# Gated messages: row addition moved from TensorE to VectorE, gelu in two operations, running sums as one scan

## The chip, the cores and the metric

The kernel runs on one core of one Trainium2 chip, as a single launch. The metric is the device time of that core in microseconds (us). Its engines are TensorE (PE, with its weight loads shown as PEld), VectorE (DVE), ScalarE (ACT), GpSimd (POOL) and SyncE (SP, which here only issues transfers).

## The reference, cut to what matters

Four graph layers over 6250 nodes with 96 features and 200000 edges, sorted by destination. The change touches the third one only, the gated messages:

```python
edge_input = jnp.concatenate([x[src], edge_attr], axis=-1)          # 96 + 32 features
messages = _gelu(edge_input @ mW1 + mb1) @ mW2 + mb2
gates = jax.nn.sigmoid(_gelu(edge_input @ gW1 + gb1) @ gW2 + gb2)   # one number for an edge
aggregated = jax.ops.segment_sum(messages * gates, dst, num_segments=x.shape[0])
```

The parts `x @ mW1[:96] + mb1` and `x @ gW1[:96] + gb1` depend on the node alone. They stand in a table of 192 numbers for a node (`table_mg`) before this stage begins. For each edge there is left: fetch the table row of its source, add `edge_attr @ [mW1[96:], gW1[96:]]`, take gelu, make the gate, weigh the 96 message features with it, and add up by destination.

## The kernel before

The stage is `sum_pass`, written once for each engine; the order of instructions on each engine is the order in which they are written, and semaphores tie the engines together. The edges lie as 128 chunks of consecutive edges (one for each partition) and are worked through in 112 batches (`BATCHES`) of `U` = 14 edges for each partition, with two halves of every buffer (`h = n % 2`).

What one batch n takes:

- SP loads the edge features of the batch into `EA[h]` (line 555, `load_batch`) and later stores the running sums `R[h]` to `run_m` in DRAM (line 562).
- POOL issues 14 indirect DMAs (`gather`, line 718), each of which fetches one table row of 192 floats for every partition into `G[h]`. The indices `sources` lie in SBUF. Before batch k it waits until the rows of batch k - 2, which lay in the same half, have been read (`hidden_ready`).
- PE multiplies the edge features into seven PSUM banks `p_h[0..6]` of 384 columns, two edges each (line 1098), as soon as gelu has read the bank for the batch before (`gelu_done`). When all 14 rows have landed (`rows_landed`) it adds them with seven products by the identity into the same banks (line 1104), and signals `hidden_ready` after each. Every f32 product appears in the trace as two MATMUL records.
- ACT takes gelu from each bank into `A[h]` (line 1434, seven operations), and later the sigmoid of 14 logits (line 1426). Each of the two functions needs its own table, so there are two table loads in a batch.
- DVE multiplies the gate half of `A` with the gate weights, which lie in PSUM (line 1936), reduces to 14 logits (line 1939), multiplies the message half with the gates, also in PSUM (line 1941), copies the gates beside them (line 1942), and then makes the running sums: 14 steps of 97 features, `R[j] = R[j-1] * keep + M[j]` (line 1962), each waiting for the one before. `keep` is 1 where an edge has the same destination as the edge before it and 0 where a new destination begins.

After the last batch POOL gathers, for each node, the running sum at its last edge (`AGG` from `run_m`), and the node update follows. Stages before it (graph convolutions) and after it (attention) are not touched.

## Time and profile before

| | us |
|---|---|
| median of 3 runs (lowest, highest) | 6086.19 (6077.7, 6109.3) |
| profiled execution, its own time | 6112.66 |
| its span | 6110.9 |
| busy in the span: PE / DVE / ACT / POOL | 4875.4 / 3646.4 / 2464.4 / 2867.0 |
| DMA, mean over the span | 124 GB/s |

The span is the time from the first to the last recorded instruction of the profiled execution. Busy time adds up an engine's instructions, and says nothing of whether somebody waited for them. The stage of the gated messages runs from the first gather at 2034.5 us to the last store of running sums at about 4311 us, more than a third of the span.

### The profile page before, as it was taken

To read this page: it belongs to the slowest core of one execution; us is meant where nothing else is said; L and a number is where in the kernel's file an instruction comes from. 1 tells how busy PE (TensorE), PEld (TensorE's weight loads), DVE (VectorE), ACT (ScalarE), POOL (GpSimd) and SP (SyncE) were. 2 spreads that over 40 slices of the span, in tenths; PEclk is the share of its full clock that TensorE was granted. 3 is DMA by queue.
4 is the path that set the end of the run, shared out by engine and by line. 5 is a ranking of instruction groups with operands and counts; after the bars stand their busy time and mean duration, and the time that the engine had idled before them with its cause. 6 is when DMAs were issued, how large, how long until landed. Compare 5 with 4: busy or idle time off the path is not lost.

```text
span 6110.9 us, 91447 instructions
## 1 busy us (share of the span) xinstructions
PE 4875.4 (80%) x32823; PEld 2841.3 (46%) x32823; DVE 3646.4 (60%) x6102; ACT 2464.4 (40%) x4311; POOL 2867.0 (47%) x3038
## 2 busy tenths in 40 slices
PE   5888999999999665565656565565479999999999
PEld 3777777777777433232333333233333333333334
DVE  7999623242232444444444444444489999999996
ACT  5777300010000132232223333222267777777775
POOL 3000000000000366666666666666347777777776
PEclk9999999989999777777777777777689999999997
DMA  2333587858878334434443343333111111111110
GB/s 63 148 147 158 185 267 221 268 174 254 261 227 267 90 116 121 121 114 120 121 121 116 120 121 114 121 115 121 36 43 51 57 51 52 56 51 56 51 57 21
DMA packets 296257, 759.72 MB, mean 124 GB/s; under 512 B 81000, under 2 KB 183464, under 8 KB 289704
## 3 DMA queue, kind: packets, MB, share of 16 engines
q1 hardware_dynamic: 217352, 595.36, 30.3%
q0 software_dynamic: 78624, 160.79, 9.8%
q8 instruction: 154, 2.52, 0.2%
q14 instruction: 127, 1.04, 0.1%
HBM read 589.77 MB, written 166.22 MB: 124 GB/s over the span
## 4 chain that ended last, share of the span: by engine, by line
PE 49%; POOL 20%; DVE 10%; issue 10%; another core or an unknown queue 7%; ACT 2%; DVEq 1%; DMA 0%; SPq 0%; ACTq 0%; POOLq 0%
PE p_e L1066 19%; POOL GA L718 19%; PE p_e L1189 12%; PE p_tr L1202 10%; PE p_mm L1173 3%; DVE VA L1718 1%; DVE GA L1718 1%; PE p_mm L985 1%; DVE R L1718 1%; DVE GA L1720 1%; DVE R L1962 1%; DVE M L1718 1%; DVEq L1902 1%; PE p_tr L924 1%
## 5 line engine op out<-in xcount | busy, mean ns | idle before, releaser
L718 POOL DMA_INDIRECT GA<-table_mg,VA x1568 | 1487.9, 949 | 2151.1 <-DMA table_mg<-VA 1388.6
L2133 DVE TENSOR_TENSOR VA<-VA,p_mm 128x1024 f32<-128x1024 f32 (+1 forms) x1274 | 1418.4, 1156 | 158.3 <-POOL VA L817 144.6
L817 POOL TENSOR_SCALAR VA<-VA 128x1024 f32<-128x1024 f32 (+1 forms) x1274 | 1244.0, 995 | 440.1 <-ACT VA L1484 435.8
L1098 PE MATMUL p_e<-BD,EA 128*128 128x384 f32 x896 | 419.1, 619 | 603.3 <-ACT GA L1434 544.9
L1484 ACT ACTIVATE VA<-p_e 128x1024 f32<-128x1024 f32 (+1 forms) x637 | 622.1, 977 | 376.8 <-PE p_e L1189 376.7
L1936 DVE TENSOR_TENSOR M<-GA,p_mm 128x1344 f32<-128x1344 f32 x112 | 174.1, 1554 | 987.7 <-ACT GA L1434 845.9
L1202 PE MATMUL p_tr<-VA,GA 128*32 128x512 f32 (+1 forms) x5096 | 658.6, 591 | 0.1
L1066 PE MATMUL p_e<-GA 128*128 128x288 bf16 x4802 | 609.1, 287 | 0.0
L1066 PE MATMUL p_e<-GA,VA 128*128 128x288 bf16 x4802 | 608.7, 287 | 0.0
L1962 DVE SCALAR_TENSOR_TENSOR R<-R,keep,M 128x97 f32<-128x97 f32 x1568 | 511.5, 326 | 133.6 <-issue 20.0
L1104 PE MATMUL p_e<-GA,C 128*128 128x384 f32 x896 | 424.1, 631 | 208.0 <-DMA GA<-table_mg,VA 204.0
L1189 PE MATMUL p_e<-T,GA 32*128 32x512 f32 x3088 | 582.8, 641 | 2.2 <-ACT VA L1484 1.1
L1098 PEld LDWEIGHTS p_e<-BD,EA 128*128 128x128 f32 x896 | 206.9, 240 | 789.7 <-issue 667.2
L1899 DVE TENSOR_REDUCE VA<-p_e 128x288 f32 (+1 forms) x196 | 89.7, 458 | 736.9 <-PE p_e L1066 736.9
L1066 PEld LDWEIGHTS p_e<-GA 128*128 128x128 bf16 x4802 | 472.3, 98 | 120.9
L1434 ACT ACT_TABLE_LOAD x112 | 143.7, 1283 | 953.5 <-remote 749.6
L1066 PEld LDWEIGHTS p_e<-GA,VA 128*128 128x128 bf16 x4802 | 472.1, 98 | 120.7
L1377 ACT ACTIVATE hT<-p_tr 96x512 f32<-96x512 f32 (+1 forms) x104 | 58.3, 565 | 1008.7 <-PE p_tr L972 976.9
L1104 PEld LDWEIGHTS p_e<-GA,C 128*128 128x128 f32 x896 | 221.6, 253 | 400.5 <-DMA GA<-table_mg,VA 232.6
L1486 ACT ACTIVATE VA<-p_e 128x512 f32<-128x512 f32 (+1 forms) x637 | 361.3, 567 | 3.7 <-PE p_e L1189 3.7
L1202 PEld LDWEIGHTS p_tr<-VA,GA 128*32 128x32 f32 x5096 | 102.8, 110 | 455.2 <-DVE VA L2133 428.3
L743 POOL COPY EA<-R 128x128 f16 (+1 forms) x49 | 21.2, 434 | 503.9 <-DVE GA L1720 461.5
(235 smaller groups left out, 7393.7 us busy)
## 6 DMA issues: line engine op xcount, KB each, us to landing
GA<-adj SPq DMA_DIRECT2D x98, 800.0 KB, 4.7
VA<-adj SPq DMA_DIRECT2D x98, 800.0 KB, 4.7
run_m<-R SPq DMA_DIRECT2D x112, 700.0 KB
GA<-adj SPq DMA_DIRECT2D x98, 768.0 KB, 4.5
VA<-adj SPq DMA_DIRECT2D x98, 768.0 KB, 4.4
H<-adj SPq DMA_DIRECT2D x56, 896.0 KB, 5.1
adj<-GA SPq DMA_DIRECT2D x25, 1568.0 KB, 5.2
adj<-VA SPq DMA_DIRECT2D x24, 1568.0 KB, 5.2
```

Source lines behind the costliest of these rows:

```text
L718: pool.indirect_dma_start(out=to, out_offset=None, in_=of, in_offset=bass.IndirectOffsetOnAxis(ap=at, axis=0)).then_inc(s, 16)
L817: pool.tensor_scalar(e, e, HIGH, LOW, ALU.min, ALU.max).then_inc(clipped, 1)
L1066: mm = pe.matmul(p_e[b][:, 0:PARTS * D], blk[b][:, s * P:(s + 1) * P], parts[:, s, :, :].rearrange("p k f -> p (k f)"), start=s == 0, stop ...
L1098: mm = pe.matmul(p_h[k][0:CH, 0:4 * D], EA[:, h, k // 2, :], BD[:, 2 * (k % 2):2 * (k % 2) + 2, :, :].rearrange("p a b f -> p (a b f)"), s ...
L1104: pe.matmul(p_h[k][0:CH, 0:4 * D].rearrange("p (a f) -> p a f", a=2), C[0:CH, C_ID:C_ID + CH], G[0:CH, h, 2 * k:2 * k + 2, 0:2 * D], start ...
L1189: mm = pe.matmul(to[:, 0:across(b)], kT[rows, d * P:(d + 1) * P], qT[b][rows, 0:across(b)], start=True, stop=True, tile_position=(e * HW, 0))
L1202: mm = pe.matmul(p_sums[e * HW:(e + 1) * HW, 0:across(b)], Vt[:, d, e, :], slot[n % SLOTS][:, e, 0:across(b)], start=d == 0, stop=d == TIL ...
L1484: act.activation(e[:, 0:2, :], p_pair[:, :, 0:across(b)], ACT.Exp).then_inc(exps_ready, 1)
L1486: act.activation(e[:, 2, :], p_e[2][:, 0:across(b)], ACT.Exp).then_inc(exps_ready, 1)
L1718: dve.tensor_tensor(hots_lo[g // 2 % HOMES], lo_pairs.to_broadcast([P, 2 * SUBS, P // 2, 2]), here_lo[b][:, these, :, :].to_broadcast([P, ...
L1962: op = dve.scalar_tensor_tensor(out=R[:, h, j, 0:MW], in0=before, scalar=keep[:, step:step + 1], in1=M[:, j, 0:MW], op0=ALU.mult, op1=ALU.add)
L2133: dve.tensor_tensor(e, e, p_mm[n % 2][:, 0:across(b)].unsqueeze(1).to_broadcast([P, 2, across(b)]), ALU.mult).then_inc(weighed, 1)
```

## The change

`p_tr0`, `p_tr1`, `p_mm0`, `p_mm1` become slices of one PSUM tensor `p_front` of four banks, so that banks 0 to 3 of the batch (`p_four`) and banks 4 to 6 (`p_front`) can each be read by one instruction. A batch has two parts: edges 0 to 7 (1536 columns) and 8 to 13 (1152 columns).

- PE only makes the edge products, one set of four and one of three banks, and signals after each part. The products with the identity are gone. It waits for `rows_added` of the batch before, part by part.
- DVE adds the gathered rows to the banks (PSUM plus SBUF) and writes the sum to `A[h]`: two operations. It waits for the rows of the batch and for the edge products. POOL waits for these additions before it gathers into the half again.
- ACT takes gelu in place in `A`, from SBUF to SBUF: two operations in the place of seven. It also spreads `keep` over the 97 features for the scan (`keep_t`, line 1439 of the changed kernel), writes the gates into `gates_t`, a row of the tensor that the scan reads (SBUF, no longer PSUM), and copies the result of the scan, which lies feature by feature, back into `R` edge by edge (line 1444).
- DVE multiplies the gate half in place, copies the last running sum into the first place of each feature's row (line 1971), reduces, multiplies the messages with the gates (line 1975, both inputs now in SBUF), and makes all running sums with one `tensor_tensor_scan` over 97 x 15 = 1455 elements, both inputs in SBUF (line 1979).

```diff
@@ -299,17 +299,25 @@
-        p_tr = [ps(f"p_tr{k}", [P, 512]) for k in (0, 1)]
-        p_mm = [ps(f"p_mm{k}", [P, 512]) for k in (0, 1)]
+        p_front = ps("p_front", [P, 4, 512])
+        p_tr = [p_front[:, k, :] for k in (0, 1)]
+        p_mm = [p_front[:, 2 + k, :] for k in (0, 1)]
...
+        hid_p = [p[0:CH, 0:n, 0:4 * D].rearrange("p k (a f) -> p k a f", a=2) for p, n in ((p_four, 4), (p_front, BANKS - 4))]
...
+        part_of = [slice(0, 8), slice(8, U)]
+        by_edge = Mr[:, :, :].rearrange("p u f -> p (u f)")[:, 0:MW * (U + 1)]
+        gated_t = by_edge.rearrange("p (f u) -> p f u", f=MW)
+        gates_t = gated_t[:, D, 1:]
+        keep_f, run_f = (v_flat[0:CH, k * MW * (U + 1):(k + 1) * MW * (U + 1)] for k in (0, 1))
+        keep_t, run_t = (a.rearrange("p (f u) -> p f u", f=MW) for a in (keep_f, run_f))
@@ -551,14 +560,14 @@
-                        sp.wait_ge(edge_product, k - 1)
+                        sp.wait_ge(edge_product, 2 * (k - 1))
...
-                    sp.wait_ge(sums_ready[k % 2], k // 2 + 1)
+                    sp.wait_ge(sums_turned, k + 1)
@@ -752,7 +761,7 @@
-                    wait(pool, hidden_ready, BANKS * (k - 1))
+                    wait(pool, rows_added, 2 * (k - 1))
@@ -1092,19 +1101,15 @@
-                    for k in range(BANKS):
-
-                        wait(pe, gelu_done, BANKS * (n - 1) + k + 1)
-                        mm = pe.matmul(p_h[k][0:CH, 0:4 * D], EA[:, h, k // 2, :],
-                                       BD[:, 2 * (k % 2):2 * (k % 2) + 2, :, :].rearrange("p a b f -> p (a b f)"),
-                                       start=True, stop=False)
-                    mm.then_inc(edge_product, 1)
-                    pe.wait_ge(rows_landed[h], 16 * U * (n // 2 + 1))
-                    for k in range(BANKS):
-                        pe.matmul(p_h[k][0:CH, 0:4 * D].rearrange("p (a f) -> p a f", a=2), C[0:CH, C_ID:C_ID + CH],
-                                  G[0:CH, h, 2 * k:2 * k + 2, 0:2 * D], start=False, stop=True
-                                  ).then_inc(hidden_ready, 1)
+                    for part, banks in enumerate((range(0, 4), range(4, BANKS))):
+
+                        wait(pe, rows_added, 2 * (n - 1) + part + 1)
+                        for k in banks:
+                            mm = pe.matmul(p_h[k][0:CH, 0:4 * D], EA[:, h, k // 2, :],
+                                           BD[:, 2 * (k % 2):2 * (k % 2) + 2, :, :].rearrange("p a b f -> p (a b f)"),
+                                           start=True, stop=True)
+                        mm.then_inc(edge_product, 1)
@@ -1428,13 +1433,16 @@
-                    wait(act, sums_ready[h], n // 2)
-                    for k in range(BANKS):
-                        act.wait_ge(hidden_ready, BANKS * n + k + 1)
-                        act.activation(A[0:CH, h, 2 * k:2 * k + 2, :],
-                                       p_h[k][0:CH, 0:4 * D].rearrange("p (a f) -> p a f", a=2), ACT.Gelu
-                                       ).then_inc(gelu_done, 1)
-                    gate(n, gates)
+                    for part, of in enumerate(part_of):
+                        act.wait_ge(rows_added, 2 * n + part + 1)
+                        act.activation(A[0:CH, h, of, :], A[0:CH, h, of, :], ACT.Gelu).then_inc(gelu_done, 1)
+                    act.activation(keep_t[:, :, 1:], keep[:, U * n:U * (n + 1)].unsqueeze(1).to_broadcast([CH, MW, U]),
+                                   ACT.Copy).then_inc(gate_ready, 1)
+                    gate(n, gates_t)
+                    act.wait_ge(sums_made, n + 1)
+                    wait(act, sums_stored[h], 16 * (n // 2))
+                    act.activation(R[:, h, :, 0:MW], run_t[:, :, 1:].rearrange("p f u -> p u f"), ACT.Copy
+                                   ).then_inc(sums_turned, 1)
@@ -1946,22 +1954,29 @@
+                dve.memset(keep_t[:, :, 0:1], 0.0)
+                dve.memset(run_f, 0.0)
+                dve.drain()
                 for n in range(BATCHES):
                     h = n % 2
+                    dve.wait_ge(rows_landed[h], 16 * U * (n // 2 + 1))
+                    for part, of in enumerate(part_of):
+                        dve.wait_ge(edge_product, 2 * n + part + 1)
+                        dve.tensor_tensor(A[0:CH, h, of, :].rearrange("p (k a) f -> p k a f", a=2), hid_p[part],
+                                          G[0:CH, h, of, 0:2 * D].rearrange("p (k a) f -> p k a f", a=2), ALU.add
+                                          ).then_inc(rows_added, 1)
+                    dve.wait_ge(gelu_done, 2 * (n + 1))
+                    gate_part = A[0:CH, h, :, D:2 * D]
+                    dve.tensor_tensor(gate_part, gate_part, gate_row.unsqueeze(1).to_broadcast([CH, U, D]), ALU.mult)
+                    dve.tensor_copy(gated_t[:, :, 0:1], run_t[:, :, U:U + 1])
                     dve.drain()
-                    dve.wait_ge(gelu_done, BANKS * (n + 1))
-                    gated(n, A[0:CH, h, :, :], gate_row, gates)
-
-                    for j in range(U):
...
-                        op = dve.scalar_tensor_tensor(out=R[:, h, j, 0:MW], in0=before, scalar=keep[:, step:step + 1],
-                                                      in1=M[:, j, 0:MW], op0=ALU.mult, op1=ALU.add)
-                    op.then_inc(sums_ready[h], 1)
+                    dve.tensor_reduce(small[:, 0, 0:U], gate_part, AX_X, ALU.add).then_inc(logit_ready, 1)
+                    dve.wait_ge(gate_ready, 2 * (n + 1))
+                    dve.tensor_tensor(gated_t[:, 0:D, 1:].rearrange("p f u -> p u f"), A[0:CH, h, :, 0:D],
+                                      gates_t.unsqueeze(2).to_broadcast([CH, U, D]), ALU.mult)
+                    wait(dve, sums_turned, n)
+                    dve.drain()
+                    dve.tensor_tensor_scan(run_f, keep_f, by_edge, 0.0, ALU.mult, ALU.add).then_inc(sums_made, 1)
```

The order on two engines follows, at a batch in the middle of the stage. First VectorE before; `GA` holds the gathered rows and `A`, `M` the weighed messages, `R` the running sums, `p_mm` gates and gate weights in PSUM:

```order
L1936 TENSOR_TENSOR M<-GA,p_mm 128x14x96 [waits gelu_done]
L1939 TENSOR_REDUCE small<-M 128x14
L1941 TENSOR_TENSOR M<-GA,p_mm 128x14x96 [waits gate_ready]
L1942 COPY M<-p_mm 128x14
L1962 SCALAR_TENSOR_TENSOR R<-R,keep,M 128x97 [waits sums_stored0]
L1962 SCALAR_TENSOR_TENSOR R<-R,keep,M 128x97 x13
```

VectorE now (`VA` holds the spread `keep` and the running sums, `M` the scan's second input; the last row is the scan):

```order
L1965 TENSOR_TENSOR GA<-p_e,GA 128x1536 [waits edge_product,rows_landed1]
L1965 TENSOR_TENSOR GA<-p_front,GA 128x1152 [waits edge_product]
L1970 TENSOR_TENSOR GA<-GA,p_front 128x14x96 [waits gelu_done]
L1971 COPY M<-VA 128x97
L1973 TENSOR_REDUCE small<-GA 128x14
L1975 TENSOR_TENSOR M<-GA,M 128x14x96 [waits gate_ready]
L1979 SCALAR_TENSOR_TENSOR VA<-VA,M 128x1455 [waits sums_turned]
```

The wait for the rows has come to VectorE, and 18 instructions of a batch have become 7. On ScalarE before, one batch from the sigmoid's table load on:

```order
L1426 ACT_TABLE_LOAD
L1426 ACTIVATE p_mm<-small,sc 128x14 [waits logit_ready]
L1434 ACT_TABLE_LOAD [waits hidden_ready]
L1434 ACTIVATE GA<-p_e 128x384 [waits sums_ready0]
L1434 ACTIVATE GA<-p_e 128x384 [waits hidden_ready] x3
L1434 ACTIVATE GA<-p_tr 128x384 [waits hidden_ready] x2
L1434 ACTIVATE GA<-p_mm 128x384 [waits hidden_ready]
```

and now:

```order
L1431 ACT_TABLE_LOAD
L1431 ACTIVATE M<-small,sc 128x14 [waits logit_ready]
L1444 ACTIVATE R<-VA 128x14x97 [waits sums_made]
L1438 ACT_TABLE_LOAD
L1438 ACTIVATE GA<-GA 128x1536 [waits rows_added]
L1438 ACTIVATE GA<-GA 128x1152 [waits rows_added]
L1439 ACTIVATE VA<-keep 128x97x14
```

The wait ahead of gelu's table load has gone behind it, and two copies have come.

## Rows read from the trace of the kernel before

**Rows 1.** Page, part 4: the chain that ended last, shares by line.

```profile
PE p_e L1066 19%; POOL GA L718 19%; PE p_e L1189 12%; PE p_tr L1202 10%; PE p_mm L1173 3%; DVE VA L1718 1%; DVE GA L1718 1%; PE p_mm L985 1%; DVE R L1718 1%; DVE GA L1720 1%; DVE R L1962 1%; DVE M L1718 1%; DVEq L1902 1%; PE p_tr L924 1%
```

**Rows 2.** Busy times in the stage: busy (instructions) by engine, granted clock, DMA, GB/s.

```profile
2115.00:4290.00 2175.00, 1265.46 (x3048) 677.60 (x3049) 1013.96 (x1962) 631.61 (x1090) 1450.38 (x1529) 0.77 0.40 119
```

**Rows 3.** Groups by line, 2110 to 4280 us: busy, mean ns | idle before, releasers.

```profile
L718 POOL DMA_INDIRECT GA<-table_mg,VA x1529 | 1450.9, 949 | 719.8 <-issue 468.1 <-remote 251.6
L1962 DVE SCALAR_TENSOR_TENSOR R<-R,keep,M 128x97 f32<-128x97 f32 x1531 | 499.6, 326 | 130.7 <-issue 19.8
L1104 PE MATMUL p_e<-GA,C 128*128 128x384 f32 x872 | 415.9, 635 | 208.0 <-DMA GA<-table_mg,VA 204.0 <-issue 4.0
...
L1936 DVE TENSOR_TENSOR M<-GA,p_mm 128x1344 f32<-128x1344 f32 x109 | 169.4, 1554 | 975.0 <-ACT GA L1434 833.4 <-issue 139.0
...
L1939 DVE TENSOR_REDUCE small<-M 128x14 f32<-128x1344 f32 x109 | 169.3, 1553 | 8.0
```

**Rows 4.** Line 718 alone: ns min/median/max, first and last start.

```profile
L718 POOL DMA_INDIRECT GA<-table_mg,VA x1568: 942/949/1046, 2034.5 to 4283.9; - x196
```

**Rows 5.** Timeline of POOL, start of batch 2: start, length, what, [idle before <-releaser].

```profile
2100.69 0.95 POOL L718 DMA_INDIRECT GA<-table_mg,VA  x1 [31.34 <-PE p_mm L1104]
2101.94 0.95 POOL L718 DMA_INDIRECT GA<-table_mg,VA  x1 [0.30 <-issue]
```

**Rows 6.** Timeline, all engines, around a stop of POOL (batches 2 to 4).

```profile
2116.97 0.95 POOL L718 DMA_INDIRECT GA<-table_mg,VA  x1 [0.30 <-issue]
...
2119.66 5.23 PE L1104 MATMUL p_e<-GA,C 128*128 128x384 f32 x8 [5.70 <-DMA GA<-table_mg,VA]
...
2126.02 0.81 PE L1104 MATMUL p_mm<-GA,C 128*128 128x384 f32 x2
...
2134.53 0.95 POOL L718 DMA_INDIRECT GA<-table_mg,VA  x1 [0.30 <-issue]
2139.95 0.33 SPq L555 DMA_DIRECT2D EA<-in_edge_t  x1
2140.04 1.28 ACT L1434 ACT_TABLE_LOAD   x1 [24.67 <-remote]
2140.49 0.95 POOL L718 DMA_INDIRECT GA<-table_mg,VA  x1 [5.01 <-remote]
```

**Rows 7.** Timeline of DVE: an addition with one input in PSUM.

```profile
2066.85 0.56 DVE L1863 TENSOR_TENSOR T<-p_mm,B 128x384 f32<-128x384 f32 x1 [16.97 <-remote]
```

**Rows 8.** Groups by line, whole span: two activations of different width.

```profile
L1484 ACT ACTIVATE VA<-p_e 128x1024 f32<-128x1024 f32 (+1 forms) x637 | 622.1, 977 | 376.8 <-PE p_e L1189 376.7
L1486 ACT ACTIVATE VA<-p_e 128x512 f32<-128x512 f32 (+1 forms) x637 | 361.3, 567 | 3.7 <-PE p_e L1189 3.7
```

**Rows 9.** Timelines of POOL and DVE early in the program: gathers beside long DVE operations.

```profile
36.42 2.23 POOL L718 DMA_INDIRECT VA<-in_dst,small  x1 [12.22 <-DVE small L1600]
...
36.06 1.78 DVE L1602 TENSOR_TENSOR keep<-GA 128x1567 f32<-128x1567 int32 x1
...
86.87 1.63 POOL L718 DMA_INDIRECT VA<-in_src,small  x1 [0.30 <-issue]
88.80 1.63 POOL L718 DMA_INDIRECT VA<-in_src,small  x1 [0.30 <-issue]
...
85.58 4.03 DVE L1682 TENSOR_TENSOR GA<-EA 112x3584 f16<-112x3584 f16 x2
```

**Rows 10.** Timeline in the stage: a gather beside a DVE product with one input in PSUM.

```profile
3025.94 1.55 DVE L1936 TENSOR_TENSOR M<-GA,p_mm 128x1344 f32<-128x1344 f32 x1
...
3027.09 0.95 POOL L718 DMA_INDIRECT GA<-table_mg,VA  x1 [0.30 <-issue]
```

**Rows 11.** Timeline of DVE: the slowest kind of element in the trace.

```profile
45.71 0.46 DVE L1623 RECIPROCAL st<-st 128x49 f32<-128x49 f32 x1 [1.10 <-issue]
```

**Rows 12.** Timeline at the end of the stage: last steps, first gather of the sums.

```profile
4305.44 5.47 DVE L1962 SCALAR_TENSOR_TENSOR R<-R,keep,M 128x97 f32<-128x97 f32 x14
...
4314.94 0.95 POOL L718 DMA_INDIRECT VA<-run_m,ends  x1 [30.08 <-DMA run_m<-R]
```

12 lines of the change are left out of this document (4 added, 8 removed).

## Prediction, made before the changed kernel was run

> **What bounds the kernel now.** I read the chain that ended last first. It names POOL's gathers, line 718, with 19% of the span, as much as the largest PE group [rows 1]. The PE lines in it belong to other stages. So in this stage the thing to watch is when POOL issues, not how busy the others are: over 2175 us PE is busy 1265, DVE 1014, ACT 632 and POOL 1450 [rows 2].
>
> POOL has its own pace. A gather takes 0.949 us in the mean [rows 3], and two of them start 1.25 us apart when nobody is waited for [rows 5]. From the last gather of one batch (2116.97) to that of the next (2134.53) are 14 steps without a stop: 17.56 us, 1.254 each [rows 6]. From the first gather of batch 2 (2100.69) [rows 5] to the last gather start (4283.9) [rows 4] are 2183.2 us, 110 batches less one step: 1539 steps of 1.4186, or 19.86 us a batch. The difference of 2.3 us a batch, 253 us in all, is the 251.6 us that POOL idles until "remote" [rows 3]: stops of 3 to 5 us at the starts of about two batches in three.
>
> One stop can be read in full [rows 6]. The last gather of batch 2 ends at 2117.92, its rows have landed at 2119.66 (1.74 us later), and PE adds them until 2126.8. Yet ACT, which waits for that, starts gelu's table load only at 2140.04, SP loads edge features at 2139.95 and POOL goes on at 2140.49, all three together, 4.5 to 5 us after POOL's last gather has ended (2135.48). All three wait for semaphores that PE raises. So what PE has finished is seen late while POOL streams gathers, and POOL pays for it, since it waits for `hidden_ready`. Why it is late the trace doesn't say.
>
> **The change part by part.**
>
> *PE.* The seven products with the identity go: 14 of 28 records a batch, at 635 ns for the first banks [rows 3]. PE isn't what POOL lacks time for, so by themselves they give nothing. What counts is that POOL's release no longer hangs on a fresh PE signal. Rows land, DVE adds them and signals. The edge products for that were made after the additions of the batch before, some 9 us of work at most (14 records at 0.64) in a gap of 17.56, so their signal has about 7 us of room. I count the 2.3 us a batch as saved: minus 253 us. If it isn't, see the third rival.
>
> *DVE.* A product with one input in PSUM costs 0.56 us for 384 columns [rows 7] and 1.554 for 1344 [rows 3]: 0.165 plus 1.03 ns a column. The two additions (1536 and 1152 columns) are then 1.75 and 1.35. Product 1.55, reduction 1.55 [rows 3] and product 1.55 stay; the copy of 97 is about 0.27. The 14 steps of 326 ns (with their gaps 5.5 us [rows 3, 12]) become one scan of 1455 elements, an operation that the trace doesn't show. From below: as a plain two-input operation, 0.165 + 1455 x 1.03 ns = 1.66 us. From above: the slowest element in the trace is the reciprocal's, (0.46 - 0.165) / 49 = 6.0 ns [rows 11], which gives 8.9 us. I take 3.2 us: each element needs the result of the one before through a product and a sum, so two element times, 0.165 + 1455 x 2.06 ns. That is nearer to the plain row, whose two arithmetic steps aren't chained.
>
> The Trainium skill ("DVE: opcode table, instruction layouts, handler registers and perf-mode slots", section 6, Datapath and trigger behaviour) says that the built-in scan runs at half throughput. By it the scan would be 3.2 us, and by the nearest row 1.66. No row of before shows a scan.
>
> *ACT.* An activation costs 567 ns for 512 columns and 977 for 1024 [rows 8]: 0.16 plus 0.80 ns a column. Gelu is 1.39 and 1.08 us; the two new copies of 1358 elements are 1.25 each. Gelu's table load of 1.28 us [rows 6] stands behind the copy of the sums and no longer waits for the rows, so it is done before they land.
>
> *The chain of a batch.* From the landing: addition 1.75, gelu 1.39 and 1.08 behind it (the second addition lies beside), so 4.3; product 1.55, copy 0.27, reduction 1.55, gaps 0.3, sigmoid 0.35: the gated product starts at 8.3 and ends at 9.9, the scan ends at 13.2. The spreading of `keep` and the sigmoid's table load (1.25 + 1.28) lie beside product and reduction. 13.2 is under 17.56, so DVE waits for POOL and not POOL for DVE, and POOL's wait for the additions of two batches ago is long met.
>
> *What the change puts in POOL's way.* Early in the program long DVE operations with both inputs in SBUF run beside gathers [rows 9]. The gather at 36.42 takes 2.23 us in place of 0.94: it ends at 38.65, 0.81 after the DVE operation (36.06 + 1.78 = 37.84). The ones at 86.87 and 88.80 take 1.63 each and end 0.9 and 0.82 after the ends of two operations at about 87.6 and 89.61. So a gather that starts inside such an operation stands until its end. With one input in PSUM nothing of the sort is seen: 0.95 in the middle of line 1936 [rows 10]. Before, the stage has only the 14 short steps with both inputs in SBUF, and the longest gather is 1.046 us [rows 4]. Now the gated product (1.55; its gates have moved from PSUM to SBUF) and the scan (3.2) are such operations, once a batch each, while POOL streams. A gather begins every 1.254 us, so the first loses 1.55 - 0.63 = 0.92 us in the mean. After it the next gather begins 1.25 later, inside the scan, which has begun 0.1 after the product: 3.2 + 0.1 - 1.25 = 2.0. Together 2.9 us a batch, 2.3 to 3.5 by how the starts fall, all on POOL's own path.
>
> The Trainium skill bears on this ("SBUF — State Buffer", section Who interferes with whom). It says that a DVE instruction with two SBUF inputs contends with a GpSimd instruction that reads SBUF, and infers that making descriptors needs only the write side, so that such a `tensor_tensor` would not hold up a gather. By that inference the delay is 0; by the rows above, 2.9. The trace contradicts the inference for gathers whose indices lie in SBUF, and I go by the trace.
>
> *Sum.* A batch is 17.56 + 2.9 = 20.46 us against 19.86: 110 x 0.6 = plus 66 us. The end: from the end of the last gather to the first gather of sums POOL idles 30.08 us [rows 12], since two batches still had to be worked off. Now it is landing 1.74, chain 13.2, copy of the sums 1.25, and store and wait as before (4314.94 - 4310.91 = 4.0): 20.2, minus 10 us. At the start the first additions come about 3 us earlier than the products with the identity, minus 3. Together 6112.7 + 66 - 10 - 3 = 6166 for the profiled execution. The median of the runs is 26.5 us under the profiled time, so 6139 us.
>
> **The rivals.**
>
> *Scan at the plain rate, same blocking (ends faster).* The scan takes 1.66 us. Its share of the delay is 1.66 + 0.1 - 1.25 = 0.5, the batch 17.56 + 1.4 = 18.98: 110 x (-0.88) - 13 = -110, so 5976 us. For it: the row of the plain operation is a measured rate of this engine. Against: every element must wait for a product and a sum. It turns slower again once scan plus product hold gathers up by over 2.4 us a batch, which is at a scan of about 2.7 us.
>
> *No blocking in this stage (ends faster).* The gathers stay at 0.95, the batch is 17.56: -253 - 13 = -266, so 5820 us. For it: the 14 steps of before also have both inputs in SBUF and cost gathers at most 0.1 us [rows 4], and it is what the page's inference gives. Against: the steps hold the inputs for a tenth of a microsecond each, and the long operations of [rows 9] block every gather that meets them.
>
> *PE's signals still come late (slower).* The release of PE's signals only when POOL stops may not care which signal it is. Then the additions of DVE wait for `edge_product`, POOL comes to its own wait for the additions, and stops as before: 2.3 us a batch in addition to the blocking, 22.76 in all, 110 x 2.9 - 13 = +306, so 6392 us. For it: in [rows 6] SP too gets a signal of the edge products late, not ACT alone. Against: the signal now has some 7 us of room, and at about one batch start in three POOL went on without a stop even before. A scan much slower than 3.2 us ends in the same region.
>
> **How the numbers follow.** The forecast, half-rate scan with blocking, gets 0.46; scan at the plain rate 0.17; no blocking 0.12; late signals or a still slower scan 0.25. The likeliest gives 6139 us, with its own range 6070 to 6205 from the 2.3 to 3.5 us of delay. The range reaches down past the plain-rate scan to 5940 and leaves out the case without blocking (0.12); above it reaches to the late signals, 6400, and leaves out what exceeds them, the reciprocal's rate for the scan among it. Faster or slower by over 0.5% is what can be told from no change, 30 us. Faster: 0.12 + 0.17 + 0.01 of the forecast's lower edge = 0.30. Within: 0.15, from the lower third of the forecast (6056 to 6117). Slower: 0.55.
>
> **What would show it.** In the profile after, line 718 should have a mean near 1.16 us (0.949 + 2.9/14) and its stops until "remote" or PE should be near nothing; the scan's row should say about 3.2 us; gathers that start inside lines 1975 or 1979 should end 0.8 us after them; DVE should idle 4 to 7 us a batch until rows land. The prediction is wrong if gathers beside the scan stay at 0.95 us, if the scan's row is under 2.7 us, or if POOL still stops at the starts of batches and DVE's additions wait for line 1108 of PE.

## The result, and the profile after

| | before | after |
|---|---|---|
| median of the runs, us | 6088.37 (10 runs) | 6271.36 (9 runs, 6239.55 to 6278.51) |
| profiled execution / its span, us | 6112.66 / 6110.9 | 6279.21 / 6277.4 |
| one batch of the stage, us | 19.86 | 21.46 |

The changed kernel is slower: the ratio is 1.0282, 95% interval 1.026 to 1.0304. The forecast was 6139 us, +0.9%; the sign was right and the time lies inside the range, but the loss is three times what the sum gave (183 us against 53 between the medians, 166.5 against 53 in the profiled executions).

In the chain that ended last the gathers have grown from 19% [rows 1] to 29%. The page's line of shares, part 4:

```profile
POOL GA L727 29%; PE p_e L1075 19%; PE p_e L1194 12%; PE p_front L1207 9%; PE p_front L1178 3%; DVE VA L1726 1%; DVE GA L1726 1%; DVE R L1726 1%; DVE GA L1728 1%; PE p_front L994 1%; DVE M L1726 1%; DVEq L1910 1%; PE p_front L933 0%; DVE VA L2148 0%
```

Busy times in the stage, to be read like [rows 2]: PE has half the records and 40% less busy time, at a granted clock of 0.66 in place of 0.77; DVE and ACT have more, and POOL shows 378 us more for the same 1529 gathers.

```profile
2115.00:4460.00 2345.00, 758.83 (x1529) 399.13 (x1527) 1309.51 (x769) 1001.73 (x768) 1828.73 (x1529) 0.66 0.37 110
```

The groups by line, 2110 to 4500 us, answer to [rows 3]: busy, mean ns | idle before, and what ended it.

```profile
L727 POOL DMA_INDIRECT GA<-table_mg,VA x1533 | 1832.5, 1195 | 515.1 <-issue 515.1
...
L1979 DVE TENSOR_TENSOR_SCAN VA<-VA,M 128x1455 f32<-128x1455 f32 x111 | 354.1, 3190 | 8.5 <-issue 0.4
...
L1444 ACT ACTIVATE R<-VA 128x1358 f32<-128x1358 f32 x112 | 279.9, 2499 | 647.3 <-DVE VA L1979 647.3
L1975 DVE TENSOR_TENSOR M<-GA,M 128x1344 f32<-128x1344 f32 x111 | 271.6, 2447 | 41.6 <-issue 31.1 <-ACT M L1431 10.5
...
L1965 DVE TENSOR_TENSOR GA<-p_e,GA 128x1536 f32<-128x1536 f32 x110 | 193.3, 1758 | 829.5 <-DMA GA<-table_mg,VA 829.5
```

POOL's 251.6 us of stops until "remote" are gone; what is left of idle time is "issue". But the mean gather has gone from 949 to 1195 ns. Line 727 alone, to be read like [rows 4], says that this is not a shift of all of them: the median is unchanged and the longest takes 3362 ns, where it was 1046.

```profile
L727 POOL DMA_INDIRECT GA<-table_mg,VA x1568: 944/949/3362, 2030.7 to 4456.3; - x196
```

One batch in the timeline (start, length, operation, [idle before <- what ended it]) shows which:

```profile
3007.28 0.31 ACT L1431 ACTIVATE M<-small,sc 128x14 f32<-128x14 f32 x1 [0.88 <-DVE small L1973]
3007.62 2.45 DVE L1975 TENSOR_TENSOR M<-GA,M 128x1344 f32<-128x1344 f32 x1 [0.37 <-ACT M L1431]
3007.77 3.00 POOL L727 DMA_INDIRECT GA<-table_mg,VA  x1 [0.30 <-issue]
3010.14 3.19 DVE L1979 TENSOR_TENSOR_SCAN VA<-VA,M 128x1455 f32<-128x1455 f32 x1
3011.08 3.01 POOL L727 DMA_INDIRECT GA<-table_mg,VA  x1 [0.30 <-issue]
3014.39 0.95 POOL L727 DMA_INDIRECT GA<-table_mg,VA  x1 [0.30 <-issue]
...
3021.27 1.76 DVE L1965 TENSOR_TENSOR GA<-p_e,GA 128x1536 f32<-128x1536 f32 x1 [7.94 <-DMA GA<-table_mg,VA]
```

The gather at 3007.77 begins 0.15 us after the gated product, and ends at 3010.77, 0.70 after it (3007.62 + 2.45 = 3010.07). The gather at 3011.08 begins inside the scan and ends at 3014.09, 0.76 after it. The other gathers take 0.95.

Over the 110 batches from 2110 to 4450 us each product and each scan holds up one gather. The one held up by the product begins 0.05 to 1.30 us after the product's start, 0.82 in the mean, and takes 2.33 us in the mean, 1.91 to 3.11; a gather that begins within 0.04 us of the start isn't held up, and the next one is. The one held up by the scan takes 3.01, nearly always the same. They end 0.70 to 0.72 and 0.75 to 0.76 us after the operation.

The account closes. From the first gather of batch 2 to the last gather start:

```profile
2097.16 0.95 POOL L727 DMA_INDIRECT GA<-table_mg,VA  x1 [31.66 <-DVE GA L1965]
...
4456.32 0.95 POOL L727 DMA_INDIRECT GA<-table_mg,VA  x1 [0.30 <-issue]
4479.86 0.94 POOL L727 DMA_INDIRECT VA<-run_m,ends  x1 [22.59 <-DMA run_m<-R]
```

are 2359.16 us for 1539 steps, 21.46 us a batch. That is POOL's own 17.56, plus 3.48 of two lengthened gathers, plus 0.43 from 13 gaps of about 4 us ended by "issue". The difference to 19.86, times 110, is +176 us; the wait at the end is 22.6 in place of 30.1 us [rows 12], -7.5; batch 2 starts at 2097.16 instead of 2100.69 [rows 5], -3.5. Together +165, and the spans differ by 166.5; the missing 1.5 lies behind the stage. The -3.5 isn't the change's work: the stage's first gather is already 3.8 us earlier (2030.7 in place of 2034.5), since the stages ahead of it ended sooner in this execution, and POOL's wait before batch 2 is 31.66 us where it was 31.34.

### The profile page after: what moved, and what is told of

It reads as the page before. It is cut to its first block, busy times and chain, and to the rows that moved or that the text cites. A ratio compares the mean times of both kernels' runs of the same rounds, so it can differ in the third digit from the quotient of the medians.

```text
span 6277.4 us, 85290 instructions
## 1 busy us (share of the span) xinstructions
PE 4337.8 (69%) x31255; PEld 2545.3 (41%) x31255; DVE 3940.3 (63%) x4872; ACT 2836.5 (45%) x3975; POOL 3250.3 (52%) x3038
## 3 DMA queue, kind: packets, MB, share of 16 engines
q8 instruction: 142, 2.33, 0.2%
## 4 chain that ended last, share of the span: by engine, by line
PE 46%; POOL 30%; issue 11%; DVE 9%; DVEq 2%; ACT 1%; another core or an unknown queue 1%; DMA 0%; ACTq 0%; SPq 0%; POOLq 0%
POOL GA L727 29%; PE p_e L1075 19%; PE p_e L1194 12%; PE p_front L1207 9%; PE p_front L1178 3%; DVE VA L1726 1%; DVE GA L1726 1%; DVE R L1726 1%; DVE GA L1728 1%; PE p_front L994 1%; DVE M L1726 1%; DVEq L1910 1%; PE p_front L933 0%; DVE VA L2148 0%
## 5 line engine op out<-in xcount | busy, mean ns | idle before, releaser
L727 POOL DMA_INDIRECT GA<-table_mg,VA x1568 | 1869.8, 1192 | 1942.3 <-DMA table_mg<-VA 1385.5
L1108 PE MATMUL p_e<-BD,EA 128*128 128x384 f32 x896 | 555.2, 794 | 1590.8 <-DVE GA L1965 1426.9
L2148 DVE TENSOR_TENSOR VA<-VA,p_front 128x1024 f32<-128x1024 f32 (+1 forms) x1274 | 1418.7, 1156 | 158.1 <-POOL VA L826 144.5
L1965 DVE TENSOR_TENSOR GA<-p_e,GA 128x1536 f32<-128x1536 f32 x112 | 196.8, 1757 | 829.6 <-DMA GA<-table_mg,VA 829.5
L1207 PE MATMUL p_front<-VA,GA 128*32 128x512 f32 (+1 forms) x5096 | 659.0, 591 | 0.1
L1444 ACT ACTIVATE R<-VA 128x1358 f32<-128x1358 f32 x112 | 279.9, 2499 | 647.3 <-DVE VA L1979 647.3
L1438 ACT ACTIVATE GA<-GA 128x1536 f32<-128x1536 f32 x224 | 284.3, 1316 | 621.4 <-DVE GA L1965 564.0
L1979 DVE TENSOR_TENSOR_SCAN VA<-VA,M 128x1455 f32<-128x1455 f32 x112 | 357.3, 3190 | 8.6 <-issue 0.4
L1975 DVE TENSOR_TENSOR M<-GA,M 128x1344 f32<-128x1344 f32 x112 | 274.1, 2447 | 42.0 <-issue 31.1
L1207 PEld LDWEIGHTS p_front<-VA,GA 128*32 128x32 f32 x5096 | 102.8, 110 | 454.9 <-DVE VA L2148 428.0
```

The lines of the kernel that those rows point to most:

```text
L727: pool.indirect_dma_start(out=to, out_offset=None, in_=of, in_offset=bass.IndirectOffsetOnAxis(ap=at, axis=0)).then_inc(s, 16)
L1108: mm = pe.matmul(p_h[k][0:CH, 0:4 * D], EA[:, h, k // 2, :], BD[:, 2 * (k % 2):2 * (k % 2) + 2, :, :].rearrange("p a b f -> p (a b f)"), s ...
L1207: mm = pe.matmul(p_sums[e * HW:(e + 1) * HW, 0:across(b)], Vt[:, d, e, :], slot[n % SLOTS][:, e, 0:across(b)], start=d == 0, stop=d == TIL ...
L1438: act.activation(A[0:CH, h, of, :], A[0:CH, h, of, :], ACT.Gelu).then_inc(gelu_done, 1)
L1444: act.activation(R[:, h, :, 0:MW], run_t[:, :, 1:].rearrange("p f u -> p u f"), ACT.Copy).then_inc(sums_turned, 1)
L1979: dve.tensor_tensor_scan(run_f, keep_f, by_edge, 0.0, ALU.mult, ALU.add).then_inc(sums_made, 1)
```

## The experiments

All sixteen kernels are compared with the kernel before on the same chip. The table gives each kernel's batch, measured as above from its own trace, and how much POOL's path exceeds its own pace of 17.56: by gathers lengthened beside DVE, by pauses put in on purpose, and by stops and gaps. A trace shows one execution, and executions of one kernel differ by some 0.5%: the profiled ones of e15 and e16 took 35 and 25 us less than their medians, and that of the kernel before 24 us more than its own, which is 0.2 to 0.3 us a batch. Differences of that size between two rows of the table say nothing.

| kernel | ratio to before (95%) | batch | lengthened | pause | stops, gaps |
|---|---|---|---|---|---|
| before | 1 | 19.86 | 0 | - | 2.3 |
| after | 1.0282 (1.026, 1.0304) | 21.46 | 3.48 | - | 0.43 |
| e1_gates_psum | 1.0027 (1.0008, 1.0045) | 20.10 | 2.21 | - | 0.34 |
| e2_product_flat | one run, 6192 us, 1.012 | 20.56 | 2.57 | - | 0.44 |
| e3_keep_psum | 0.9962 (0.994, 0.9985) | 19.71 | 1.48 | - | 0.68 |
| e4_both_psum | 1.0007 (0.9989, 1.0024) | 19.98 | 0.01 | - | 2.46 |
| e5_adds_only | 1.0013 (0.9992, 1.0035) | 20.00 | 0 | - | 2.48 |
| e6_scan_only | 1.0262 (1.0245, 1.0279) | 21.21 | 3.38 | - | 0.34 |
| e7_before_third | 1.0013 (1.0002, 1.0023) | 20.07 | 0 | - | 2.55 |
| e8_both_psum_third | 1.0025 (1.0012, 1.0038) | 20.12 | 0 | - | 2.55 |
| e9_both_psum_pause | 1.0039 (1.0027, 1.0052) | 20.32 | 0 | 2.77 | 0 |
| e10_two_pauses | 1.043 (1.0412, 1.0448) | 22.38 | 0 | 4.86 | 0 |
| e11_before_pause | 1.0089 (1.0076, 1.0102) | 20.38 | 0 | 2.86 | 0 |
| e12_adds_pause | 1.006 (1.0047, 1.0073) | 20.37 | 0.05 | 2.77 | 0 |
| e13_memset_no_drain | 1.0032 (1.0019, 1.0044) | 19.90 | 0 | 0.47 | 1.91 |
| e14_pause_every_2nd | 0.9976 (0.9955, 0.9997) | 19.85 | 0 | 1.80 | 0.53 |
| e15_pause_every_3rd | 1.003 (1.0018, 1.0042) | 19.99 | 0 | 1.45 | 1.02 |
| e16_before_pause_2nd | 1.0022 (1.0007, 1.0038) | 20.08 | 0 | 1.84 | 0.71 |

### Which operation holds gathers up, and by what

e1_gates_psum puts the gates back into PSUM, so that the gated product has one input in SBUF:

```diff
-                    gate(n, gates_t)
+                    gate(n, gates)
...
-                                      gates_t.unsqueeze(2).to_broadcast([CH, U, D]), ALU.mult)
+                                      gates.unsqueeze(2).to_broadcast([CH, U, D]), ALU.mult)
+                    dve.tensor_copy(gates_t, gates)
```

> The changed kernel, but the sigmoid writes the gates to PSUM (as the kernel before did), the gated product reads them there, and a small copy (97-wide operations aside, 14 elements, about 0.18 us) puts them beside the messages for the scan. So the product has one input in SBUF and the scan still has two. Theory A (a gather that starts inside a VectorE operation with both inputs in SBUF stands until its end): no gather is lengthened by the product any more, only the scan lengthens one a batch, by 1.9 to 3.1 us by where it starts; a batch goes from 21.46 to 20.0 to 21.1 us, so 40 to 160 us less than the changed kernel. Theory B (long VectorE operations as such hold gathers up, wherever their inputs lie): two gathers a batch stay near 3 us, and the time stays at that of the changed kernel. On the product's own 2.44 us: if the transposed write (a step of 60 bytes) is what makes it slow it stays at 2.44, if it is the second SBUF input it falls to 1.55.

Its timeline has one long gather a batch, and it belongs to the scan; the product of the same length goes by without one.

```profile
3032.97 2.45 DVE L1975 TENSOR_TENSOR M<-GA,p_front 128x1344 f32<-128x1344 f32 x1 [0.34 <-issue]
3032.97 0.95 POOL L727 DMA_INDIRECT GA<-table_mg,VA  x1 [0.30 <-issue]
3034.22 0.95 POOL L727 DMA_INDIRECT GA<-table_mg,VA  x1 [0.30 <-issue]
...
3035.50 3.20 DVE L1980 TENSOR_TENSOR_SCAN VA<-VA,M 128x1455 f32<-128x1455 f32 x1
3036.73 2.73 POOL L727 DMA_INDIRECT GA<-table_mg,VA  x1 [0.30 <-issue]
```

So two inputs in SBUF are what holds a gather up. This one placement takes the ratio to the kernel before from 1.0282 to 1.0027, 2.5% of the kernel.

e2_product_flat leaves both inputs in SBUF but writes the product as it is read, edge by edge, to an unused place. The messages are thereby left out of the running sums.

```diff
-                    dve.tensor_tensor(gated_t[:, 0:D, 1:].rearrange("p f u -> p u f"), A[0:CH, h, :, 0:D],
+                    dve.tensor_tensor(G[0:CH, h, :, 2 * D:3 * D], A[0:CH, h, :, 0:D],
```

> The changed kernel, but the gated product writes its 96 features for an edge side by side to an unused place, so the weighed messages are left out of the running sums. Both inputs stay in SBUF. If the transposed write made the product slow, it takes 1.55 us in place of 2.44, the gather beside it takes about 2.1 in place of 3.0, and a batch falls by about 0.9 us to 20.6 (about 100 us in all). If the second input in SBUF, or a lock against POOL, made it slow, it stays at 2.44.

The product's row, 2110 to 4340 us:

```profile
L1976 DVE TENSOR_TENSOR GA<-GA,M 128x1344 f32<-128x1344 f32 x110 | 172.1, 1564 | 41.0 <-issue 27.2 <-ACT M L1431 13.8
```

The product now takes 1.56 us in place of 2.45. The 0.88 us are the price of writing the 96 features of an edge 60 bytes apart. It isn't the second input in SBUF: e1 has the gates in PSUM, and its product still takes 2.43. It still holds up a gather, for less: 2.57 us a batch are lost, near the 2.9 of the prediction, which had counted with a product of 1.55.

e3_keep_psum moves the other input: `keep` is spread into three PSUM banks, and PE's second part waits for the scan. e4_both_psum does that and e1's edit too.

```diff
-        keep_f, run_f = (v_flat[0:CH, k * MW * (U + 1):(k + 1) * MW * (U + 1)] for k in (0, 1))
+        keep_f = p_front[:, :, :].rearrange("p k f -> p (k f)")[0:CH, 0:MW * (U + 1)]
+        run_f = v_flat[0:CH, 0:MW * (U + 1)]
...
+                        if part:
+                            wait(pe, sums_made, n)
```

> The changed kernel, but the spread keep lies in the three PSUM banks of the second part, so the scan has one input in SBUF. The product keeps two. TensorE makes the second part's edge products only after the scan; ScalarE has one more small copy. Theory A: the scan stays at 3.2 us, but no gather is lengthened by it; the product still lengthens one by about 2.1 us; a batch is 19.7 to 20.4 us, 120 to 190 us less than the changed kernel. Theory B: nothing changes. Theory C (a scan is slow because of two SBUF reads): its row would fall toward 1.7 us.

> Both: gates and keep in PSUM, so no long VectorE operation of a batch has two inputs in SBUF. Theory A: every gather takes 0.95 us, POOL runs at its own pace of 17.56 us a batch and some 0.4 for the rare gaps, and the time is about 380 us under the changed kernel's, 5890 us, under both kernels. Rival: with no pause left for POOL, TensorE's signals (edge products) come late again as in the kernel before, VectorE's additions wait for them, and a batch stays at 20 us or over (6100 us).

POOL's gathers, 2110 to 4280 us, of e3 and then of e4:

```profile
L728 POOL DMA_INDIRECT GA<-table_mg,VA x1535 | 1616.6, 1053 | 543.0 <-issue 492.3 <-DVE GA L1969 50.7
```

```profile
L728 POOL DMA_INDIRECT GA<-table_mg,VA x1520 | 1439.1, 947 | 725.5 <-issue 478.4 <-DVE GA L1969 247.2
```

With both inputs moved no gather is lengthened: 947 ns. But 247.2 us of stops stand where the kernel before had 251.6. e4 is the case "no blocking in this stage", for which the prediction gave 5820 us; it takes 6118.56, ratio 1.0007. The saving of the stops, which the prediction credited without condition, does not come by itself. And e3, which keeps one short hold-up (the product's, 1.48 us a batch) and with it few stops, is the fastest kernel of the study, 0.4% under before: clear of the spread of the runs, but small.

### Which half of the change costs

e5_adds_only takes the additions, the two gelus and PE's part and keeps the 14 steps. e6_scan_only keeps PE's additions and seven gelus, and takes product, scan and copy back (a few lines of each):

```diff
+                    for part, of in enumerate(part_of):
+                        dve.wait_ge(edge_product, 2 * n + part + 1)
+                        dve.tensor_tensor(A[0:CH, h, of, :].rearrange("p (k a) f -> p k a f", a=2), hid_p[part],
...
-                    op.then_inc(sums_ready[h], 1)
+                    op.then_inc(sums_turned, 1)
```

```diff
+                    dve.tensor_tensor(gated_t[:, 0:D, 1:].rearrange("p f u -> p u f"), A[0:CH, h, :, 0:D],
+                                      gates_t.unsqueeze(2).to_broadcast([CH, U, D]), ALU.mult)
...
+                    dve.tensor_tensor_scan(run_f, keep_f, by_edge, 0.0, ALU.mult, ALU.add).then_inc(sums_made, 1)
```

> Half of the change: VectorE adds the gathered rows, gelu in two operations, but the running sums stay 14 steps, with gates in PSUM, and nothing is spread or turned. VectorE has no long operation with two SBUF inputs. Its chain in a batch is 3.1 + 1.3 + 1.55 + 1.55 + 0.35 + 1.55 + 0.18 + 5.5 = 15.1 us, under POOL's 17.56. If only VectorE's two-input operations cost time, POOL runs freely: 17.9 us a batch, 220 us under the kernel before (5880). If a TensorE signal arrives late whenever POOL has no pause (as in the run with gates and keep in PSUM, where POOL stood for 270 us), the edge products of the next batch, made right after the additions, have some 10 us of room: the stops come back in part and a batch takes 18.5 to 20 us (5950 to 6110).

> The other half: TensorE adds the rows and ScalarE takes gelu in seven operations as before, but product and scan are as in the changed kernel (both with two inputs in SBUF), with the two copies on ScalarE. Product and scan lengthen two gathers a batch by about 4 us together, or 17.56 + 4 = 21.6 us a batch if POOL's pauses let TensorE's signals through (6280 us, as the changed kernel). If the late signals come on top of it: 17.56 + 4 + 2.3 = 23.9 us, 6530 us.

Groups of POOL in the stage, e5 (to 4280 us) and e6 (to 4420 us):

```profile
L727 POOL DMA_INDIRECT GA<-table_mg,VA x1520 | 1438.4, 946 | 728.1 <-issue 475.5 <-DVE GA L1956 252.6
```

```profile
L724 POOL DMA_INDIRECT GA<-table_mg,VA x1525 | 1809.3, 1186 | 501.6 <-issue 501.6
```

The first half alone changes nothing (1.0013): POOL now waits for DVE's additions instead of PE's, for the same 252 us. The second half alone is nearly the whole loss (1.0262): 1186 ns a gather and no stops, with PE's additions still in place. So it is not the release by DVE that removed the stops in the changed kernel, as the prediction reasoned; they go where product and scan hold gathers up, whichever engine signals.

### Is it room that POOL lacks?

e7_before_third gives the kernel before, and e8_both_psum_third gives e4, room for the rows of three batches, so that POOL waits for additions one batch older.

```diff
-                    wait(pool, hidden_ready, BANKS * (k - 1))
+                    wait(pool, hidden_ready, BANKS * (k - 2))
...
+                        gather(G3[0:CH, k % 3, j, :], table_mg, sources[:, U * k + j:U * k + j + 1],
+                               rows_landed[k % 3])
```

> The kernel before with room for the gathered rows of three batches (192 of the 288 columns of a row were used), so POOL waits for the identity products of three batches ago. Theory D (TensorE's signals come up to 20 us late while POOL streams, but do come): POOL has 17 us more room and stops hardly ever, 17.6 to 18.3 us a batch if the other engines keep up, 170 to 250 us less than before. Theory E (they come only when POOL stops): POOL stops later but as long, once in three or four batches, and the others lose the batch that they wait: 19 to 20 us a batch, within 90 us of before.

> Gates and keep in PSUM, and room for the gathered rows of three batches. VectorE's chain is about 14.5 us. Theory D: POOL runs at 17.56 to 18.2 us a batch, 200 to 260 us less than before (5850 to 5910). Theory E: VectorE waits for TensorE's signals until POOL stops at the end of its room; 19 to 20 us a batch, no better than with two (6118).

The group of gathers of e7, to 4280 us:

```profile
L720 POOL DMA_INDIRECT GA<-table_mg,VA x1526 | 1443.5, 946 | 746.4 <-issue 446.1 <-remote 273.9 <-PE p_mm L1106 26.5
```

With the room of a whole batch more the stops until "remote" still cost 274 us (70 of 3.9 us, where the kernel before has 66 of 3.8); the 26.5 us are the one wait at the start. So the stops are no lack of two or three buffers: with more room for POOL, PE's signals come later still, 10.7 us after the product in the mean where it was 7.1 (by the trace's record of signals, see below). The timeline of e4 shows one late signal and the stop behind it (DVE, PE, SP, and POOL's next gather):

```profile
3013.26 2.98 PE L1111 MATMUL p_e<-BD,EA 128*128 128x384 f32 x8
...
3023.32 3.19 DVE L1984 TENSOR_TENSOR_SCAN VA<-p_front,M 128x1455 f32<-128x1455 f32 x1
3026.66 4.18 PE L1111 MATMUL p_front<-BD,EA 128*128 128x384 f32 x6 [10.42 <-DVE VA L1984]
3034.83 1.76 DVE L1969 TENSOR_TENSOR GA<-p_e,GA 128x1536 f32<-128x1536 f32 x1 [8.32 <-remote]
3036.73 4.94 PE L1111 MATMUL p_e<-BD,EA 128*128 128x384 f32 x8 [5.90 <-issue]
3041.78 0.33 SPq L565 DMA_DIRECT2D EA<-in_edge_t  x1
3041.78 1.36 DVE L1969 TENSOR_TENSOR GA<-p_front,GA 128x1152 f32<-128x1152 f32 x1 [5.19 <-PE p_e L1111]
3043.41 0.94 POOL L728 DMA_INDIRECT GA<-table_mg,VA  x1 [6.37 <-DVE GA L1969]
```

PE finished the bank set `p_front` at 3030.84, but DVE reads it only at 3041.78, 4.7 us after POOL has stopped (3043.41 - 6.37 = 3037.04). The addition at 3034.83 is late too: the edge products that it reads, the `p_e` set, were finished at 3016.24. The row at 3041.78 names `p_e` as what ended its wait, since the next `p_e` set happens to end then, but by the program this addition waits for the `p_front` set alone. It is the picture of [rows 6].

The trace also records when each semaphore was raised, for most signals though not all, and this shows on which side the delay lies. In e4, 84 of the 159 recorded signals of PE in the stage (`edge_product`) were raised over 1 us after the end of the last product before them, up to 17.6 us; in the kernel before 366 of 585 (`hidden_ready`, 7.1 in the mean and up to 16.0), in e7 370 of 592 (10.7, up to 23.4), in e5 98 of 165. In the changed kernel it is none of 106, in e1 none of 118. So the semaphore itself is raised late, and not only the waiting engine slow to see it. The ends of products are modelled in a trace, but a delay of 10 us and more is far beyond one product's length.

### A pause on purpose

If signals are seen only when the stream of gathers has a gap, a gap made on POOL should do it. e9 adds to e4, after the seventh gather of each batch, a drain of POOL and a short operation on unused columns; e11 adds the same to the kernel before, e12 to e5. e10 has two, of half the columns.

```diff
+                        if j in (6,) and k < 2 * ITER - 2:
+                            pool.drain()
+                            pool.memset(scr[:, 0:600], 0.0)
```

> e4_both_psum (gated product and scan each with one input in PSUM, no gather held up) with one pause on POOL a batch: after the seventh gather POOL drains and sets 600 unused columns to zero. Theory L (what TensorE has finished is seen only when POOL's stream of gathers has a gap): the pause of 1 to 1.5 us lets the signals of TensorE through in time, the stops of about 2.4 us a batch go, and a batch is 17.56 + about 1.3 = 18.9 us against 20.0: about 6000 us, ratio to before 0.982. Rival M (the signals are late for another reason, and the hold-ups by VectorE help because they are long, 2 to 3 us, or because they are VectorE's): the stops stay at about 2.4 us and the pause comes on top: 21.2 us a batch, about 6240 us, ratio 1.022.

> As e9_both_psum_pause, with two pauses a batch of half the columns (300) each, after the fourth and the eleventh gather. Theory L: no stop, pauses of 0.7 to 1 us each, 19.0 to 19.5 us a batch, between 6010 and 6065 us. Rival M: stops as in e4_both_psum and the pauses on top, about 21.4 us a batch, 6260 us.

> The kernel before with nothing changed but the pause of e9_both_psum_pause in each batch (drain, then 600 unused columns set to zero after the seventh gather). Theory L: the stops until remote (about 250 us) go and leave the pause, 110 x 1.3 = 143 us: about 110 us less, ratio 0.982. Rival M: stops stay, ratio 1.02.

> e5_adds_only (additions on VectorE, the 14 steps kept) with the same pause. Theory L: stops go, 18.9 us a batch, ratio 0.982. Rival M: ratio 1.02. If this one gains and e11_before_pause doesn't, it is the room that the edge products have that decides, not the pause alone.

The groups of POOL of e9 and of e11, 2110 to 4280 us, then a pause in e9's timeline:

```profile
L729 POOL DMA_INDIRECT GA<-table_mg,VA x1491 | 1414.6, 949 | 441.2 <-issue 441.1
L772 POOL MEMSET scr<- 128x600 f32 x107 | 64.0, 598 | 250.8 <-issue 250.8
```

```profile
L719 POOL DMA_INDIRECT GA<-table_mg,VA x1488 | 1409.1, 947 | 440.1 <-issue 440.1
L762 POOL MEMSET scr<- 128x600 f32 x106 | 63.3, 598 | 255.4 <-issue 255.4
```

```profile
3031.93 0.95 POOL L729 DMA_INDIRECT GA<-table_mg,VA  x1 [0.30 <-issue]
3035.22 0.60 POOL L772 MEMSET scr<- 128x600 f32 x1 [2.34 <-issue]
3035.97 0.95 POOL L729 DMA_INDIRECT GA<-table_mg,VA  x1 [0.15 <-issue]
```

Every stop is gone, in the kernel before as well, where nothing of the change is present. PE's recorded signals of `edge_product` are prompt again, too: none of 123, 192, 103 and 191 comes over 1 us late in e9, e10, e11 and e12. That part of the expectation (Theory L) holds in all four. Its price was wrong: I had the pause at 1 to 1.5 us, and it is 2.8, because the drain alone takes 2.34. So e9, e11 and e12 pay a little more for their pauses than was paid in stops, e10 with two pauses pays twice as much, and none is faster.

e13 leaves the drain out; e14 and e15 make e9's pause in every second and every third batch, and e16 makes e11's in every second.

```diff
-                        if j in (6,) and k < 2 * ITER - 2:
+                        if j in (6,) and k % 2 == 0:
```

> e9_both_psum_pause without the drain: POOL sets the 600 unused columns between the seventh and the eighth gather, at once behind them. If any other instruction in the stream lets the signals through, the stops stay away and a batch is 17.56 + 0.6 + 0.3 = 18.5 us: about 5950 us, ratio 0.974. If POOL has to stand empty for a while (the 2.3 us before the memset in e9), the stops of 2.4 us stay and the memset comes on top, or hides in them: 20.0 to 20.9 us a batch, ratio 1.001 to 1.015.

> e9_both_psum_pause with the pause in every second batch only: half its price, 1.39 us a batch. If one gap clears what has gathered in two batches (in e4_both_psum POOL ran on for about three batches between stops), a batch is 18.95 us: about 6000 us, ratio 0.982. If the signals of every batch need a gap of their own, stops come in the other batches: 20 us or more, ratio 1.0 or over.

> The same with the pause in every third batch: 0.92 us a batch. If a gap lasts for three batches, 18.5 us a batch, ratio 0.974; if only for two, a stop in every third batch stays and it is 19.5 to 20.5 us, ratio 0.99 to 1.005.

> The kernel before with the pause in every second batch. Its stops came at the starts of two batches in three, and POOL's own wait hangs on TensorE in each batch, so I expect less than in e14: stops in about half of the batches stay, 1.39 + about 1 us a batch, 19.9 us, ratio 0.995 to 1.003; if one gap is enough for two batches here too, 0.982.

POOL's groups in the stage of e13, e14 and e15:

```profile
L729 POOL DMA_INDIRECT GA<-table_mg,VA x1525 | 1445.0, 948 | 659.2 <-issue 452.2 <-DVE GA L1973 207.0
L772 POOL MEMSET scr<- 128x600 f32 x107 | 66.0, 617 | 0.0
```

```profile
L729 POOL DMA_INDIRECT GA<-table_mg,VA x1528 | 1447.0, 947 | 515.5 <-issue 453.1 <-DVE GA L1973 61.9
L772 POOL MEMSET scr<- 128x600 f32 x54 | 32.3, 598 | 170.6 <-issue 170.6
```

```profile
L729 POOL DMA_INDIRECT GA<-table_mg,VA x1518 | 1437.3, 947 | 569.1 <-issue 450.8 <-DVE GA L1973 118.2
L772 POOL MEMSET scr<- 128x600 f32 x37 | 22.1, 597 | 142.6 <-issue 142.6
```

Another instruction between two gathers is not enough: in e13 most of the stops stay (207 us). POOL has to stand empty. And a rarer pause is longer: the drain takes 2.11 us in the mean in e10 (a pause every 7 gathers), 2.34 in e9 (every 14), 3.16 in e14 (170.6 / 54, every 28) and 3.85 in e15 (142.6 / 37, every 42). The hoped-for 18.5 and 18.95 us a batch didn't come: what pauses cost less, they cost more each, and stops return between them. The sum of the last three columns of the table is 2.33 in e14, 2.38 in e13 and 2.47 in e15, beside 2.3 in the kernel before.

That is the finding behind the table. In no kernel of the study does that sum fall under 2.15 us a batch, however it is split among hold-ups, pauses and stops. Only e3 (2.15) and e14 (2.33) have an interval under 1, by 0.4% and 0.2%, and e14's nearly reaches 1. As far as these kernels go, hold-ups cost only what they exceed some 2.3 us a batch by. It is a regularity over eighteen kernels; no run shows what sets the amount.

## Why the prediction was wrong in size

The direction and the hold-ups were right; the loss in the profiled executions was forecast at 53 us and measured at 166.5. Of the 113 us between them, some 64 come from the hold-ups (3.48 us a batch in place of 2.9), some 47 from gaps that the sum put at nothing (0.43 a batch), and 2.5 from the end of the stage.

- *POOL's pace bounds the stage, and the chain of a batch fits beside it.* Right. DVE's additions wait for rows, 829.5 us in all, or 7.5 a batch; the prediction had "4 to 7".
- *The stops go.* They went, minus 251.6 us, so the term was right, but by luck: the reason given, that the new signal has room, was wrong. e5 has the same room and keeps its stops; e6 keeps PE's signal and loses them; e11 loses them with a pause alone. The rival that "PE's signals still come late" was right about the signals in kernels without hold-ups (e4, e5, e8), and wrong in adding its price to that of the blocking: the two are alternatives.
- *A product with two inputs in SBUF and the scan each hold up one gather, to 0.8 us after their end.* Right: 0.70 to 0.76, and e1, e3 and e4 take them away one by one. The inference of the Trainium skill that was weighed there ("SBUF — State Buffer", section Who interferes with whom) is contradicted by this stage's own rows: by it the gathers that took 3.00 and 3.01 us would have taken 0.95.
- *The scan takes 3.2 us.* Right: 3.190, which is 2.08 ns an element beyond the 0.165 us of the start, twice the 1.03 of a plain product, and the half throughput that the Trainium skill states ("DVE: opcode table, instruction layouts, handler registers and perf-mode slots", section 6) agrees.
- *The product takes 1.55 us.* **This is the term that failed.** It takes 2.447, since it writes across the features; the row that it was priced by [rows 3] writes in order. e2 measures the difference, 0.88 us. The diff showed the new output pattern (`gated_t[:, 0:D, 1:].rearrange("p f u -> p u f")`), and none of the rows read beforehand has such a write; the cost should have been bounded from above, not taken from the nearest row. In e2, where it takes 1.56, a batch is 0.9 us shorter, 99 us in all. And e2's 20.56 us would have met the forecast of 20.46 by luck alone: 2.57 of hold-ups where 2.9 was forecast, and 0.44 of gaps where nothing was.
- *The first gather begins 0.63 us into the product in the mean.* It begins later, 0.82 us in the mean and over 1.08 in half of the batches, so the starts aren't spread evenly over a step; why isn't shown. It loses what is left of the product less 0.24 us (0.71 us of lag less its own 0.95), 1.39 us in place of 0.92. The longer product adds 0.90 to the forecast, the later start takes 0.19 back and the lag and own length 0.24. The scan's gather loses 2.06, where 2.0 was forecast. Together they are 3.48 us a batch, at the top of the 2.3 to 3.5 that was kept as the forecast's own range.
- *Nothing else stops POOL.* **The second term that failed**, put at nothing: 0.43 us a batch of gaps at "issue". They are 13 gaps of 3.5 to 4.3 us, each before the second gather of every eighth batch, 112 gathers apart. The hold-ups don't bring them: shorter ones, mostly of 2.2 to 2.8 us, stand at many of the same places in the kernel before (0.18 us a batch), e4 (0.24) and e5 (0.21), and there were none in e8 and in e9 to e12. What they are stays open.
- *The copies cost ACT 1.25 us each.* The one that spreads `keep` takes 1.32, the one back into `R` 2.50 (line 1444), reading across the features. It is off the path except at the end of the stage, where it and the longer product, 1.25 and 0.9 us, make the saving 7.5 us in place of 10.
- *The first additions come 3 us earlier.* This can't be seen: POOL waits 31.66 us before batch 2, where it waited 31.34. The 3.5 us come from ahead of the stage, and in e1 to e6 batch 2 starts at 2101.5 to 2103.7, no earlier than before. That the term fits is luck.

With the measured terms the sum is 17.56 + 3.48 + 0.43 = 21.47 a batch, and 6112.7 + 177 - 7.5 - 3.5 = 6279, the profiled execution's time. The measured time lies inside the range, which was kept that wide for late signals and a slower scan, not for the product or the gaps.

What stays open: why signals come late while POOL streams gathers. The runs show when it ends (POOL stands empty in a drain, or gathers are held up for long), what does not help (a third buffer, another signal, a short operation in the stream), and that what it costs is 2.3 to 2.6 us a batch in the five kernels without hold-up or pause. Two readings fit: signals need gaps (a short operation of another kind isn't one), or POOL has work left when its records end, which piles up at some 0.05 us a gather (3.85 against 2.11 us of drain for 35 gathers more) and delays others until it is worked off. That rate gives 0.7 us for 14 gathers, not 2.3, so it can't be the whole price. The data of the gathers, at least, don't pile up: counted off in order, the last packet of a gather ends 1.4 us after the gather's record in the median and at most 3.2 us after it in e4, against 1.4 and 3.6 in the changed kernel. No run tells the two readings apart.

## What to carry to other kernels

Beside a stream of indirect gathers, look at every long VectorE operation's inputs: one of them in PSUM is the difference between 0.95 and 3 us for the gather that meets it, 2.5% of this kernel for the gates alone. Before crediting a saving to the end of a stall, ask what else has filled the same gap: here stops, hold-ups and pauses replaced each other at the same price, so that only their excess over some 2.3 us a batch counted. Price an operation with a transposed output by its own kind, and take the upper bound where no row has one.
